# The last slice of a weight product in split form, with its low parts made by GpSimd

## The diff under test

Slice 3 of M gets the split form: ScalarE rounds the slices of wq and wk, GpSimd subtracts, and TensorE runs three fp32r matmuls per column block. The parts lie in the place that `cT_h0` takes later. Slice 3 now stands in one piece after the turn of the quantised rows. The key bias row is split as well (high by ScalarE, low by VectorE), with ones rounded to fp32r. GpSimd fills the bfloat16 ones first, and the warm-up matmuls wait for one fill, not two. A number of steps of all engines change their order.

```diff
 # GpSimd
+            nc.gpsimd.memset(ones_b[:], 1.0).then_inc(S["id_ready"], 1)
+            nc.gpsimd.memset(ones[:], 1.0).then_inc(S["id_ready"], 1)
             cleared = own.mark(nc.gpsimd.memset(ident[:], 0.0))
-            nc.gpsimd.memset(ones[:], 1.0).then_inc(S["id_ready"], 1)
-            nc.gpsimd.memset(ones_b[:], 1.0).then_inc(S["id_ready"], 1)
...
+            def weights_low(i, j):
+                w = (wq, wk)[j]
+                low("w_hi", 2 * i + j + 1, "w_lo", w_split[i][:, 2 * j + 1, :], w[:, SPLIT[i], :], w_split[i][:, 2 * j, :])
...
             affine(0)
             affine(1)
+            weights_low(0, 0)
+            weights_low(0, 1)
             low("la_hi", 1, "la_lo", la_l, la, la_h)
             norm_rows(LN2 + 0, TPB)
             wT_low(0)
             wT_low(1)
-            wT_low(2)
-            wT_low(3)
-            norm_rows(LN2 + 2, TPB)
             pool.wait_ge(S["d_b"], 16)
             for r in range(RT):
                 nc.gpsimd.tensor_scalar(eb[:, r, :], ...)
+            wT_low(2)
+            wT_low(3)
+            norm_rows(LN2 + 2, TPB)
...
 # ScalarE
+            def vu_high():
+                act.wait_ge(S["vu_ready"], 1)
+                nc.scalar.copy(vu_h[:], vu[:]).then_inc(S["vu_hi"], 1)
+            def weights_high(i):
+                for j, (w, d_w) in enumerate(((wq, d_wq), (wk, d_wk))):
+                    act.wait_ge(d_w[SPLIT[i]], 16)
+                    nc.scalar.copy(w_split[i][:, 2 * j, :], w[:, SPLIT[i], :]).then_inc(S["w_hi"], 1)
...
             rows_scaled(2)
             rows_scaled(3)
+            weights_high(0)
             act.wait_ge(S["d_la"], 16)
             nc.scalar.copy(la_h, la).then_inc(S["la_hi"], 1)
+            aqT_evac(1)
             act.wait_ge(S["d_wT"], 16)
             wT_high(0)
-            aqT_evac(1)
             wT_high(1)
...
 # VectorE
+            def vu_low():
+                dve.wait_ge(S["vu_hi"], 1)
+                tt(vu_l[:], vu[:], vu_h[:].bitcast(F32), ALU.subtract).then_inc(S["vu_lo"], 1)
...
+            vu_low()
             x2(0)
...
 # TensorE
-            pe.wait_ge(S["id_ready"], 2)
+            pe.wait_ge(S["id_ready"], 1)
             for _ in range(WARM):
...
+            def m_split(i, ms=range(KT)):
+                k = SPLIT[i]
+                qh, ql, kh, kl = (w_split[i][:, j, :] for j in range(4))
+                for m in ms:
+                    cols = slice(m * P, (m + 1) * P)
+                    pe.wait_ge(S["w_hi"], 2 * i + 2)
+                    mm(bank[m][:], qh[:, cols], kh, start=k == 0, stop=False)
+                    pe.wait_ge(S["w_lo"], 2 * i + 1)
+                    mm(bank[m][:], ql[:, cols], kh, start=False, stop=False)
+                    pe.wait_ge(S["w_lo"], 2 * i + 2)
+                    ins = mm(bank[m][:], qh[:, cols], kl, start=False, stop=k == KT - 1)
+                    if k == KT - 1:
+                        ins.then_inc(S["m_done"], 1)
...
             def key_bias():
-                pe.wait_ge(S["vu_ready"], 1)
+                pe.wait_ge(S["ones_rounded"], 1)
+                pe.wait_ge(S["vu_hi"], 1)
                 pe.wait_ge(S["fold_sb"], 1)
-                mm(bank[U_BANK][:], ones[:], vu[:], start=True, stop=True).then_inc(S["u_done"], 1)
+                mm(bank[U_BANK][:], ones_r[:], vu_h[:], start=True, stop=False)
+                pe.wait_ge(S["vu_lo"], 1)
+                mm(bank[U_BANK][:], ones_r[:], vu_l[:], start=False, stop=True).then_inc(S["u_done"], 1)
...
             quantised(0)
             quantised(1)
-            m_slice(3, range(0, 2))
             column_sums(1)
             turn_quantised(1)
-            m_slice(3, range(2, 4))
+            m_split(0, range(0, 2))
+            m_split(0, range(2, 4))
             sums(0)
             sums(1)
             quantised(2)
...
```

More of the change, by code:

```diff
@@ L112, in two_blocks @@
         cT_h = [sb(f"cT_h{b}", wide, F32R) for b in range(BATCH)]
+        SPLIT = (3,)
+        w_split = [sb(f"w_split{i}", [P, 4, D], F32R, place[f"cT_h{i}"]) for i in range(len(SPLIT))]
         ctx = sb("ctx", [P, BATCH, CT, D])
@@ L174, in two_blocks @@
         vu = sb("vu", [P, D], F32, place["u_bc"])
+        vu_l = sb("vu_l", [P, D], F32R, place["u_bc"])
+        vu_h = sb("vu_h", [P, D], F32R, place["qb"] + NT * ER * 4)
+        ones_r = sb("ones_r", [P, P], F32R)
         st = sb("st", [P, 4 * NT, 6])
@@ L200, in two_blocks @@
         sm = sb("sm", [P, 5, NT])
-        spare = sb("spare", [P, 1])
         assert free[0] <= nc.sbuf_usable_end, free[0]
@@ L209, in two_blocks @@
         names = """d_wq_first d_vecs d_la d_wT d_lb d_w1T d_a d_b d_bias d_out
-            id_ready rstd_ready vq_ready vu_ready cq_ready la_lo wT_lo eb_ready ctx_lo cT_lo weff_lo shift_prod resb_ready
-            x_u ctx_u m_hi u_sb aqT_ready la_hi wT_hi ctx_hi cT_hi yT_hi tmp_sb hr_ready gex_ready
+            id_ready rstd_ready vq_ready vu_ready vu_hi vu_lo ones_rounded cq_ready la_lo wT_lo eb_ready ctx_lo cT_lo weff_lo shift_prod resb_ready
+            x_u ctx_u m_hi u_sb w_hi w_lo aqT_ready la_hi wT_hi ctx_hi cT_hi yT_hi tmp_sb hr_ready gex_ready
             ea_hi eb_hi lb_hi ea_lo eb_lo lb_lo tmpT_hi tmpT_lo fold_sb weff_hi q_hi shift_sum probs p_hi
@@ L393, in _ @@
             inverse_root(4 * NT, TPB)
-            low("eb_hi", 1, "eb_lo", eb_l[:, 0, :], eb[:, 0, :], eb_h[:, 0, :])
             seen[0] -= TPB - 1
             inverse_root(4 * NT + TPB, TPB)
+            low("eb_hi", 1, "eb_lo", eb_l[:, 0, :], eb[:, 0, :], eb_h[:, 0, :])
             low("eb_hi", 2, "eb_lo", eb_l[:, 1, :], eb[:, 1, :], eb_h[:, 1, :])
@@ L407, in _ @@
             cT_low(4)
-            weff_sum(0)
             pool.wait_ge(S["c_done"], 1)
@@ L412, in _ @@
             norm_rows(LN3 + TPB, TPB)
+            weff_sum(0)
             shift_products(1)
             shift_products(2)
+            cT_low(5)
             weff_sum(1)
             shift_products(3)
-            cT_low(5)
             cT_low(6)
@@ L420, in _ @@
             ctx_low(2)
+            weff_low(0)
+            weff_low(1)
+            weff_sum(2)
             ctx_low(3)
-            weff_sum(2)
-            weff_low(0)
+            weff_sum(3)
             ctx_low(4)
             ctx_low(5)
-            weff_sum(3)
             ctx_low(6)
+            weff_low(2)
+            weff_low(3)
             ctx_low(7)
-            weff_low(1)
-            weff_low(2)
             pool.wait_ge(S["d_bias"], 16)
             norm_rows(LN4 + 0, 1)
-            weff_low(3)
             norm_rows(LN4 + 1, 1)
@@ L437, in _ @@
             norm_rows(LN4 + 2, 1)
+            norm_rows(LN4 + 3, 1)
             biased(2)
-            norm_rows(LN4 + 3, 1)
             biased(3)
@@ L445, in _ @@
             act.dma_start(wq[:, 0, P:D], wq_d[:, 0, P:D]).then_inc(d_wq[0], 16)
-            act.wait_ge(S["id_ready"], 1)
-            nc.scalar.activation(spare[:], ones[:, 0:1], ACT.Relu)
+            act.wait_ge(S["id_ready"], 2)
+            nc.scalar.copy(ones_r[:], ones[:]).then_inc(S["ones_rounded"], 1)
+            def vu_high():
[5 more added lines that the diff above has]
+                    nc.scalar.copy(w_split[i][:, 2 * j, :], w[:, SPLIT[i], :]).then_inc(S["w_hi"], 1)
             def rows_scaled(t):
@@ L561, in _ @@
             m_high(3)
+            tmp_evac(0)
             act.wait_ge(S["d_a"], 16)
@@ L564, in _ @@
                 nc.scalar.copy(ea_h[:, r, :], ea[:, r, :]).then_inc(S["ea_hi"], 1)
-            tmp_evac(0)
             normalised(LN2, 2)
+            normalised(LN2, 3)
             tmp_evac(1)
-            normalised(LN2, 3)
             yT_evac(LN2, 2)
@@ L574, in _ @@
             tmp_evac(2)
+            tmp_evac(3)
             act.wait_ge(S["d_lb"], 16)
             nc.scalar.copy(lb_h[:], lb[:]).then_inc(S["lb_hi"], 1)
-            tmp_evac(3)
             ctx_high(0)
@@ L581, in _ @@
                 .then_inc(S["hr_ready"], 1)
-            ctx_high(1)
             cT_high(0)
             cT_high(1)
+            ctx_high(1)
             act.wait_ge(S["gd_ready"], NT)
@@ L592, in _ @@
                     .then_inc(S["tmpT_hi"], 1)
+            vu_high()
+            cT_high(2)
             fold_evac(0)
-            cT_high(2)
             cT_high(3)
@@ L611, in _ @@
             normalised(LN3, 3)
-            shift(1)
             act.wait_ge(S["c_ready"], 1)
@@ L615, in _ @@
             yT_evac(LN3, 3)
+            shift(1)
             q_evac(0)
             shift(2)
-            q_evac(1)
             ctx_high(2)
@@ L622, in _ @@
             ctx_high(5)
+            q_evac(1)
             ctx_high(6)
-            shift(3)
             ctx_high(7)
             weff_high(0)
+            shift(3)
             weff_high(1)
             softmax(0)
+            weff_high(2)
+            p_evac(0)
             softmax(1)
-            p_evac(0)
-            weff_high(2)
+            softmax(2)
             weff_high(3)
-            softmax(2)
             p_evac(1)
```

(27 more changed lines are left out.)

## The computation

```python
q1 = fake_quant(layernorm(x), ...); q2 = fake_quant(ctx, ...)
x = x + q1 @ q2                                  # layer 0, attention
xf = layernorm(x)                                # layer 0, feed-forward: router, LoRA, weight
x = x + xf @ weight.T + lora
Q = layernorm(x) @ Wq + bq                       # layer 1, attention
K = ctx @ Wk + bk
x = x + softmax(Q @ K.T / sqrt(512)) @ ctx
```

## Where the time went without the edit

| | before |
|---|---|
| median of 3 runs | 110.27 us (109.86 to 111.71) |
| the profiled execution's own time | 110.04 us |
| its span | 108.3 us |
| granted TensorE clock | 1.0 |
| TensorE matmuls (PE) busy | 103.4 us, 95% |
| VectorE (DVE) busy | 69.3 us, 64% |
| ScalarE (ACT) busy | 61.2 us, 56% |
| GpSimd (POOL) busy | 70.0 us, 65% |
| chain that ended last, by engine | PE 72%, DVE 10%, DMA 5%, ACT 4% |

### Its profile

How to read it: one execution, slowest core, us unless ns; L and a number is a source line. 1 busy time by engine, 2 the same in 40 slices (tenths; PEclk the granted TensorE clock), 3 DMA queues, 4 the chain that set the end, 5 groups by cost and what they waited for, 6 DMA issues and landing times.

```text
span 108.3 us, 1670 instructions
## 1 busy us (share of the span) xinstructions
PE 103.4 (95%) x567; PEld 79.8 (74%) x567; DVE 69.3 (64%) x195; ACT 61.2 (56%) x112; POOL 70.0 (65%) x83
## 2 busy tenths in 40 slices
PE   5999999998999999999999999999999999999990
PEld 5644344544988977768699999888888788888890
DVE  0286779998997789769953092218417883772641
ACT  3104696967998917169775983599573244253100
POOL 4002404459799979977699589799999469366000
DMA  1999999999940020000000000000000000000072
GB/s 64 284 361 350 389 391 412 418 421 415 424 197 0 0 97 3 6 0 0 0 0 0 0 9 0 0 0 0 0 0 0 9 0 0 0 0 0 5 285 97
DMA packets 4712, 12.55 MB, mean 116 GB/s; under 512 B 608, under 2 KB 1632, under 8 KB 4192
## 3 DMA queue, kind: packets, MB, share of 16 engines
q1 hardware_dynamic: 4416, 11.99, 29.1%
q10 hardware_dynamic: 288, 0.46, 1.3%
HBM read 11.40 MB, written 1.05 MB: 115 GB/s over the span
## 4 chain that ended last, share of the span: by engine, by line
PE 72%; DVE 10%; DMA 5%; ACT 4%; POOL 2%; issue 2%; SPq 2%; DVEq 0%; POOLq 0%
PE bank L966 14%; PE bank L968 14%; PE bank L967 14%; DMA x<-in_x 5%; PE bank L1101 5%; PE bank L1051 5%; PE bank L1130 4%; PE bank L1127 4%; PE bank L1126 4%; DVE st L692 3%; PE bank L1066 2%; PE bank L1149 2%; PE bank L1069 2%; ACT y L491 1%; ACT qi L453 1%
## 5 line engine op out<-in xcount | busy, mean ns | idle before, releaser
L319 POOL TENSOR_TENSOR rstd<-ve,mhalf 128x2 f32<-128x2 f32 (+1 forms) x13 | 8.7, 668 | 22.1 <-DVE nmean L712 8.2
L757 DVE TENSOR_TENSOR yT_l<-bank,yT_h 128x512 fp32r<-128x512 f32 x12 | 8.0, 689 | 11.6 <-ACT yT_h L497 11.6
L984 PE MATMUL bank<-wk,wq 128*128 128x512 f32 x32 | 15.0, 612 | 0.1
L491 ACT ACTIVATE y<-res,nmr,rstd 128x512 f32<-128x512 f32 x12 | 9.6, 814 | 5.8 <-POOL nmr L327 5.8
L497 ACT CAST yT_h<-bank 128x512 fp32r<-128x512 f32 x12 | 6.8, 590 | 7.6 <-PE bank L1051 7.4
L984 PEld LDWEIGHTS bank<-wk,wq 128*128 128x128 f32 x32 | 6.0, 198 | 6.5 <-issue 5.8
L341 POOL TENSOR_TENSOR cT_l<-cT,cT_h 128x512 fp32r<-128x512 f32 x8 | 10.1, 1290 | 0.7 <-ACT cT_h L483 0.7
L341 POOL TENSOR_TENSOR ctx_l<-ctx,ctx_h 128x512 fp32r<-128x512 f32 x8 | 10.2, 1304 | 0.6 <-ACT ctx_h L478 0.6
L461 ACT ACTIVATE cu<-ctx,vecs,con 128x1024 int32<-128x1024 f32 x4 | 4.9, 1237 | 6.4 <-DMA ctx<-in_ctx 6.4
L692 DVE BATCH_NORM_STATS2 st<-res 128x6 f32<-128x512 f32 x12 | 8.1, 689 | 0.2
L1126 PE MATMUL bank<-yT_h,m_h 128*128 128x256 f32 x32 | 8.1, 285 | 0.0
(11 more groups left out here) (168 smaller groups left out, 290.9 us busy)
## 6 DMA issues: line engine op xcount, KB each, us to landing
ctx<-in_ctx SPq DMA_DIRECT2D x4, 512.0 KB, 8.7
cT<-in_ctxT SPq DMA_DIRECT2D x2, 1024.0 KB, 10.9
x<-in_x SPq DMA_DIRECT2D x2, 512.0 KB, 7.1
wT<-in_wT SPq DMA_DIRECT2D x1, 1024.0 KB, 12.7
w1T<-in_w1T SPq DMA_DIRECT2D x1, 1024.0 KB, 12.6
wq<-in_wq SPq DMA_DIRECT2D x3, 256.0 KB, 7.0
wk<-in_wk SPq DMA_DIRECT2D x3, 256.0 KB, 7.0
out<-res SPq DMA_DIRECT2D x3, 256.0 KB, 2.0
```

The source lines that it names most:

```text
L319: nc.gpsimd.tensor_tensor(rstd[:, i:i + n], ve[:, i:i + n], mhalf[:, 0:n], ALU.pow)\
L491: nc.scalar.activation(y[t][:], res[:, t, :], ACT.Identity, bias=nmr[:, i:i + 1], scale=rstd[:, i:i + 1])\
L757: tt(yT_l[:, :, t, :], bank[TILE_BANK[t]][:].rearrange("p (k t) -> p k t", k=KT), yT_h[:, :, t, :].bitcast(F32), ALU.subtract).then_inc(S[ ...
L984: ins = mm(bank[m][:], wq[:, k, m * P:(m + 1) * P], wk[:, k, :], start=k == 0, stop=k == KT - 1)
```

## Expected

The prediction took TensorE to bound the kernel: the start of its dense part, from about 26 us, plus the work in it. A turn 2.3 us later, less 0.4 and a little absorbed, gave about +1.7: 112.0 us, range 109.9 to 113.2.

## Timing with the edit

The kernel now needs 2.3% more time.

| | before | after |
|---|---|---|
| median | 110.75 us (109.86 to 111.71, 4 runs) | 113.59 us (112.88 to 113.72, 4 runs) |
| ratio after / before | | 1.0232, 95% interval 1.0174 to 1.0290 |
| the profiled execution's own time, its span | 110.04 us, 108.3 us | 113.67 us, 111.9 us |
| TensorE matmuls busy | 103.4 us, 95% | 104.5 us, 93% |
| VectorE, ScalarE, GpSimd busy | 69.3, 61.2, 70.0 us | 71.5, 62.2, 72.7 us |

What follows compares the result with a forecast made beforehand.

Steps and rivals of the forecast that it cites:

- +2.3 - 0.4, less a little that later gaps absorb: Whole kernel: turn of the normalised rows 2.3 us later, key bias saving 0.4 us in the dense part; about +1.7 us.
- The prediction's rival for a faster time: Split slice 3: low parts early, TensorE not standing, later gaps closed; saves 0.4 to 0.8 us, 109.4 us; no separate chance.

## Looking back

### Why the prediction was right in the middle and wrong in the sum

**The main cause is the split of slice 3, as predicted.** The prediction said that TensorE would stand in the split slice for GpSimd's low parts until 23.6 us, and that the turn of the normalised rows, and with it the stretch in which TensorE hardly ever waits, would start 2.3 us later than 25.82. The kernel before with the split alone took 112.30 us, 1.0171 times the kernel before that was timed beside it (1.0071 to 1.0270). In its profile the second low part ends at 23.54 us, the turn starts at 28.15, and the span is 110.5 us instead of 108.3. Float32 slice 3 cost TensorE 3.5 us, but in two stretches for most of which it would else have waited for VectorE and ScalarE (with the slice moved away, 1.07 of the first 1.7 us show as a wait for VectorE); the split form needs less of TensorE (about 2.8 us), but its inputs come when those stretches are over.

**The step that failed is the sum, "+2.3 - 0.4, less a little that later gaps absorb".** Two terms of it were wrong: the gain of 0.4 us from the key bias turned into a loss, and a slower start of TensorE, put at nothing, cost 1.0 us. The measured 113.59 us lie above the upper end of the range, 113.2; with a warm-up of 32 matmuls instead of 24, and no slow start, the kernel took 112.78.

- *The key bias was to give back 0.4 us, as its matmuls lie in the dense stretch.* The matmuls did shrink, from 0.86 to 0.46 us. But VectorE has to subtract for the low part first. This step takes 1.44 us, and it stands ahead of the residual of the feed-forward step: that residual starts 1.5 us after the start of the matmul that it needs (51.08 to 52.59), before it was 0.4 us (48.04 to 48.48). TensorE then waits 0.38 us for the turn of the rows made from it, and 0.18 us once more ahead of the queries. From the start of the key bias to the first queries of layer 1 it takes 4.73 us after and 4.24 before: 0.5 us lost where 0.4 were to be saved. Not all of that need be the key bias. Two orders changed at the same place (the second tile's residual now comes ahead of the first tile's moments, the second turn behind the query bias), and no run parts them from it. From the first turn to the end the kernel needs 82.8 us after and 82.5 us before: the rest of the change, key bias and orders together, costs 0.3 us.
- *The start was taken as unchanged.* In the profile after, TensorE pauses for 0.74 us between the warm-up matmuls and the first weights and then does 7 matmul records in the 6 us from 4 to 10 us, where it did 14 before. The first 20 records of M take 11.5 us instead of 9.3. With 32 instead of 24 warm-up matmuls the pause was gone, the records took 9.1 us, and the turn came at 28.14 instead of 29.14 us: of the 2.3 us by which those records ended earlier, 1.0 us reached the turn and the end, and waits for VectorE and for the low parts took the rest.

The three terms close for the profiled executions: 2.3 (split) + 1.0 (slow start) + 0.3 (key bias and orders) = 3.6 us, and the spans are 111.9 and 108.3 us. The shares depend on what is there already, as the waits hide one another. Taken alone the split costs 2.2 us of span (110.5 for 108.3), and the rest of the change 0.4 us beside it (110.9, with the longer warm-up). With the split taken out, the old fills and a start at full pace, the rest costs 1.1 us (109.4), and the split on top of it 1.5 (110.9 for 109.4); another run of that kernel was 0.7 us shorter, so these two figures are the less sure. So the split is between 1.5 and 2.2 of the 3.6 us, the largest of the three terms either way.

**The slow start doesn't need the new order of the fills**, though that makes the warm-up begin and end 0.28 us earlier: with the old order put back the profile showed the same slow start (11.7 us for the 20 records), as the weights came 0.59 us after the warm-up had ended. Whether the 0.28 us make it more frequent wasn't shown. How often each kernel starts so is open: only profiled executions show it, and one of before was seen. Of the four runs of the changed kernel three are within 0.2 us of the profiled 113.67; the fourth, 112.88, lies where the runs with the longer warm-up lie (112.60 to 112.88, and one at 114.53), which suggests, and no more, that it started at full pace.

The prediction's rival for a faster time, low parts early enough and no wait, didn't come true even with ScalarE's casts moved 2.7 us forward (and 32 warm-up matmuls): the second low part ended only 0.75 us earlier (22.75 for 23.50), as GpSimd's subtractions now met VectorE's rounding of the quantised rows (2.90 us instead of 0.83). TensorE waited, its granted clock then fell to 0.50 for 2.8 us, and the kernel took 114.95 us.

### What to carry to other kernels

Fewer TensorE cycles bring nothing in a stretch where TensorE waits anyway, and a form that needs more steps on other engines can carry the work out of that stretch into the dense one behind it; look at when its inputs are ready, not at its length. When a saving in the dense stretch costs a new step on another engine, follow what that engine does next: here a 0.4 us gain came back as waits. Losses ahead of the same wait don't simply add up: the slow start cost 1.7 us without the split and 1.0 with it. A warm-up has to last until the first data have surely landed, not until they usually do.

### What the runs showed of the hardware

- **TensorE ran at half pace after a pause, with the granted clock shown as 1.00.** After pauses of 0.59, 0.74 and 0.80 us ahead of the first weights three to five times in a row a record (half a float32 matmul of 512 columns) came only 0.85 us after the one before; in the five profiles with a pause of 0.39 us or less, or none, they came every 0.43 us from the second or third on. The window of 4 to 10 us shows a granted clock of 1.00 in both cases, so the pace of the matmuls has to be read beside it. In the run with the earlier casts the granted clock did show it: 0.50, the level of 1.2 GHz, from 23.4 to 26.2 us, after TensorE had been busy for 2.59 of 5.40 us. The Trainium skill, "TensorE: Matmul & The Clock Gate", section "What's actually happening", knows two states, 1.2 and 2.4 GHz, and says that the number of slow matmuls at the start changes from run to run; the two paces here, 0.85 and 0.43 us, one twice the other, and the three to five slow steps agree with that.
- **VectorE and GpSimd waited for one another's whole instructions.** VectorE's rounding took 0.41 to 0.43 us a tile where no GpSimd subtraction was under way when it began, and 1.49 to 1.77 us where one was. All five such roundings ended 0.28 to 0.29 us after that subtraction did: one each in the kernel after, with the old fills and without the split (1.50, 1.50 and 1.77 us), two in the run with the earlier casts (1.49 us each). VectorE's low part of the key bias, 1.44 us, ended 0.55 us after the GpSimd subtraction beside which it began (52.66 for 52.11), and 0.54 to 0.56 us after it in the five other profiles with that step. GpSimd's low part of a slice of weights took 1.28 us where neither was under way, and 1.42 to 1.72 us where a rounding, or the conversion of the context, had begun on VectorE before it. The Trainium skill, "SBUF — State Buffer", section "Who interferes with whom", says that VectorE and GpSimd share a pair of SBUF ports, which the first to issue holds for its whole instruction, and that VectorE asks for it in a two-port mode or with two inputs in SBUF. The constant 0.29 and 0.55 us behind the end of GpSimd's instruction agree with that.
